# Intra-chunk product of a gated linear-attention kernel: one fp32 matmul becomes three fp32r passes, and a unit's q and gates share the old unit's buffer

**Profiler page.** How to read it: one execution, slowest core, us unless ns; L and a number is a source line. 1 busy time by engine, 2 the same in 40 slices (tenths; PEclk the granted TensorE clock), 3 DMA queues, 4 the chain that set the end, 5 groups by cost and what they waited for, 6 DMA issues and landing times. The chain is left out here.

```text
span 1905.2 us, 27497 instructions
## 1 busy us (share of the span) xinstructions
PE 1854.3 (97%) x8024; PEld 1406.9 (74%) x8024; DVE 1256.4 (66%) x2425; ACT 1086.4 (57%) x2124; POOL 1035.9 (54%) x858
## 2 busy tenths in 40 slices
PE   5989999999999999999999999999999999999996
PEld 4767777777777777777777777777777777777774
DVE  5576667676666666667677767666666666766663
ACT  4555566555555655565556555655565556555653
POOL 3345555555555555555566655555555555555564
PEclk9999999999999999999999999999999999999998
DMA  7322111111111111020343211111111102111112
GB/s 228 116 89 73 51 55 54 52 56 38 65 51 57 59 44 61 28 83 35 131 144 110 59 53 56 40 64 52 56 59 44 61 28 83 33 66 50 56 61 83
DMA packets 69594, 127.66 MB, mean 67 GB/s; under 512 B 7505, under 2 KB 8097, under 8 KB 69537
## 3 DMA queue, kind: packets, MB, share of 16 engines
q1 hardware_dynamic: 68880, 125.33, 20.3%
q0 software_dynamic: 656, 1.64, 0.3%
HBM read 114.10 MB, written 12.85 MB: 67 GB/s over the span
## 5 line engine op out<-in xcount | busy, mean ns | idle before, releaser
L469 PE MATMUL pO<-wh,yq 128*128 128x512 f32 (+1 forms) x1032 | 348.6, 398 | 5.9 <-POOL yq L1378 5.6
L1373 POOL TENSOR_TENSOR yw<-yw,s 128x512 f32<-128x512 f32 x128 | 165.7, 1294 | 276.5 <-ACT yw L767 276.5
L1378 POOL TENSOR_TENSOR yq<-yw,yq 128x512 fp32r<-128x512 f32 x128 | 183.4, 1433 | 199.4 <-ACT yq L767 199.4
L469 PE MATMUL pQ<-xh,wh 128*128 128x512 f32 x512 | 250.4, 489 | 0.0
L1046 DVE SCALAR_TENSOR_TENSOR dec<-pS,scal,dec 128x128 f32<-128x128 f32 x512 | 143.9, 343 | 159.5 <-PE pS L469 126.2
L767 ACT ACTIVATE yq<-yw 128x512 fp32r<-128x512 f32 x128 | 81.0, 633 | 286.4 <-DVE yw L1095 286.4
L767 ACT ACTIVATE pZ<-pY 128x512 f32<-128x512 f32 x128 | 74.5, 582 | 296.9 <-PE pY L469 296.9
L469 PEld LDWEIGHTS pO<-wh,yq 128*128 128x128 f32 (+1 forms) x1032 | 195.6, 190 | 52.4 <-issue 6.5
L469 PE MATMUL pG<-xh,wh 128*128 128x512 f32 x512 | 218.5, 427 | 0.0
L1353 POOL TENSOR_SCALAR_AFFINE_SELECT dec<-gb 128x512 f32<-128x512 f32 x128 | 84.2, 658 | 241.2 <-issue 131.0
L469 PE MATMUL pO<-wl,yq 128*128 128x512 f32 x512 | 203.4, 397 | 0.0
(11 more groups left out here) (185 smaller groups left out, 4102.8 us busy)
## 6 DMA issues: line engine op xcount, KB each, us to landing
raw<-wstream SPq DMA_DIRECT2D x224, 256.0 KB, 4.0
gb<-decay_rows SPq DMA_DIRECT2D x128, 256.0 KB, 3.5
acc<-x SPq DMA_DIRECT2D x16, 256.0 KB, 8.3
fg<-gate_layer SPq DMA_DIRECT2D x16, 256.0 KB, 2.9
fx<-x SPq DMA_DIRECT2D x16, 256.0 KB, 3.3
out<-fg SPq DMA_DIRECT2D x16, 256.0 KB, 2.1
x_hi<-xh SPq DMA_DIRECT2D x2, 1024.0 KB, 4.9
x_lo<-xl SPq DMA_DIRECT2D x2, 1024.0 KB, 7.4
```

Source lines behind the costliest of these rows:

```text
L469: return nc.tensor.matmul(o, l, r, start=start, stop=stop)
L1373: tt(heads(yw[:, :]), heads(yw[:, :]), chunk_of(s_v, s), ALU.mult).then_inc(g_t, 1)
L1378: tt(yl[:, :], yw[:, :], yh[:, :].bitcast(F32), ALU.subtract).then_inc(g_yl, 1)
```

**Timings so far.**

| What | Value |
|---|---|
| Median of 3 runs | 1906.57 us (1904.7 to 1907.3) |
| The profiled execution's own time | 1907.01 us |
| Its span in the profile | 1905.2 us |
| TensorE matmul (PE) busy | 1854.3 us, 97% |
| TensorE weight load (PEld) busy | 1406.9 us, 74% |
| VectorE (DVE) busy | 1256.4 us, 66% |
| ScalarE (ACT) busy | 1086.4 us, 57% |
| GpSimd (POOL) busy | 1035.9 us, 54% |
| Granted TensorE clock, mean of the span | 0.993 |

**Task.**

```python
scores = jnp.einsum('bhnid,bhnjd->bhnij', qc, kc)
decay = jnp.where(causal, jnp.exp(G[..., :, None] - G[..., None, :]), 0.0)
y_intra = jnp.einsum('bhnij,bhnjd->bhnid', scores * decay, xc)      # xc = v * dt
...
y_inter = jnp.einsum('bhnid,bhnde->bhnie', qc * jnp.exp(G)[..., None], prev)
y = (y_intra + y_inter).reshape(B, H, L, D).transpose(0, 2, 1, 3)
rms = jnp.sqrt(jnp.mean(jnp.square(y), axis=-1, keepdims=True) + RMS_EPS)
y = y / rms * gnorm_w
gate = (hidden_states @ Wg.T).reshape(B, L, H, D)
y = y * (gate * jax.nn.sigmoid(gate))
return y.reshape(B, L, H * D) @ Wo.T
```

**Modification.** The product of decayed scores and values becomes three fp32r passes. VectorE now writes the decayed scores back into pS. ScalarE copies them into dech (the high part), and VectorE subtracts to get decl. ScalarE copies the values a second time, into vh, and VectorE subtracts to get vl, once per unit. The GpSimd mask that refills dec for the next step now waits for the decay of the scores instead of for the product. To make room in SBUF, q32 and s32 are halved: the query head h of the new unit is written where chunk h of the old unit has just been used, and v32 has one buffer instead of two. ScalarE's copies of two output weight slabs in step 1 are moved behind the copy of y.

```diff
-        q32 = sb("q32", 2 * R * UNIT)
-        s32 = sb("s32", 2 * R * UNIT)
+        q32 = sb("q32", R * UNIT)
+        s32 = sb("s32", R * UNIT)
...
         def chunk_of(v, s):
-            return v[:, s // CU, :, (s % CU) * C:(s % CU + 1) * C]
+            return v[:, :, s, :] if s < CU else v[:, s - CU, :, :]
+
+        def head_of(v, par, h):
+            return v[:, h, :, :] if par == 0 else v[:, :, h, :]
...
             def scores(t, s, u):
...
-                pe.wait_ge(v_sf, after(t - 1))
+                pe.wait_ge(v_dl, after(t - 1))
...
             def attention(t, s, k, u):
-                pe.wait_ge(v_sf, after(t))
+                pe.wait_ge(a_dh, after(t)); pe.wait_ge(v_dl, after(t))
                 if s % CU == 0:
-                    pe.wait_ge(a_v, after(u))
+                    pe.wait_ge(a_v, after(u)); pe.wait_ge(v_vl, after(u))
                 pe.wait_ge(v_yg, after(t - 1))
-                intra = mm(pY[:, :], chunk(v32, s), dec[:, :], True, s == 0)
+                intra = mm3(pY[:, :], chunk(vh, s), chunk(vl, s), dech[:, :], decl[:, :], True, s == 0)
...
+            def scores_hi(t):
+                act.wait_ge(v_sf, after(t)); act.wait_ge(pe_y, after(t - 1))
+                f(dech[:, :], pS[:, :], ACT.Copy).then_inc(a_dh, 1)
...
             def values(u, usb, t, k):
...
-                f(v32[usb][:, :], pK[:, :], ACT.Copy).then_inc(a_v, 1)
+                f(v32[usb][:, :], pK[:, :], ACT.Copy)
+                f(vh[usb][:, :], pK[:, :], ACT.Copy).then_inc(a_v, 1)
...
                     if not (first and s == 0):
                         rms(t - 1)
+                    if nxt:
+                        exp_cum(t + 1, s + 1, T)
+                    if ahead and h == 3:
+                        values_t(un)
+                    scores_hi(t)
+                    if not (first and s == 0):
+                        y_hi(t - 1)
...
-                    last = stt(out=dec[:, c], in0=pS[:, c], scalar=scal_v[:, DT, s, h:h + 1], in1=dec[:, c],
+                    last = stt(out=pS[:, c], in0=pS[:, c], scalar=scal_v[:, DT, s, h:h + 1], in1=dec[:, c],
                                op0=ALU.mult, op1=ALU.mult)
...
+            def scores_lo(t):
+                dve.wait_ge(a_dh, after(t))
+                minus(decl[:, :], pS[:, :], dech[:, :]).then_inc(v_dl, 1)
+
+            def values_lo(u, usb):
+                dve.wait_ge(a_v, after(u))
+                minus(vl[usb][:, :], pK[:, :], vh[usb][:, :]).then_inc(v_vl, 1)
...
                     decayed_scores(t, s)
+                    if s % CU == 0:
+                        values_lo(U + s // CU, 0)
                     if not (first and s == 0):
                         gated(t - 1)
+                    scores_lo(t)
...
             def mask(c, par, T):
...
-                pool.wait_ge(pe_y, after(c - 1))
+                pool.wait_ge(v_sf, after(c - 1))
...
-            def q_sum(p, par, h):
+            def q_sum(p, par, h, free=None):
                 pool.wait_ge(v_rope, after(p))
-                tt(q_v[:, par, h, :], tq[:, :], tr[:, :], ALU.add).then_inc(g_q, 1)
+                if free is not None:
+                    pool.wait_ge(g_qe, after(free))
+                tt(head_of(q_v, par, h), chunks(tq[:, :]), chunks(tr[:, :]), ALU.add).then_inc(g_q, 1)
```

More of the change, by code:

```diff
@@ L138, in build @@
         kn = [sb(f"kn{i}", UNIT) for i in range(2)]
-        v32 = [sb(f"v32{i}", UNIT) for i in range(2)]
+        v32 = [sb("v32", UNIT)] * 2
+        vh = [sb("vh", UNIT, F32R)] * 2
+        vl = [sb("vl", UNIT, F32R)] * 2
+        dech = sb("dech", 512, F32R)
+        decl = sb("decl", 512, F32R)
         kr = sb("kr", UNIT)
@@ L152, in build @@
         xl_v = xl[:, :].rearrange("p (k t) -> p k t", k=KT)
-        q_v = q32[:, :].rearrange("p (u h t) -> p u h t", u=2, h=R)
-        s_v = s32[:, :].rearrange("p (u h t) -> p u h t", u=2, h=R)
+        q_v = q32[:, :].rearrange("p (a b t) -> p a b t", a=R, b=CU)
+        s_v = s32[:, :].rearrange("p (a b t) -> p a b t", a=R, b=CU)
         def slab(w, k):
@@ L159, in chunk_of, with chunks @@
         def chunk_of(v, s):
-            return v[:, s // CU, :, (s % CU) * C:(s % CU + 1) * C]
+            return v[:, :, s, :] if s < CU else v[:, s - CU, :, :]
+        def head_of(v, par, h):
+            return v[:, h, :, :] if par == 0 else v[:, :, h, :]
+        def chunks(t):
+            return t.rearrange("p (c t) -> p c t", c=CU)
         def chunk(t, s):
@@ L185, in build @@
         biasB = st32[:, :]
[L186 to L192, removed]
+        ashwin = fg[1][:, 0:KT * 2 * RANK].rearrange("p (k r) -> p k r", k=KT)
+        gateP = [fg[1][:, 256 + i * 16:272 + i * 16].rearrange("p (t b) -> p t b", t=NT) for i in range(BATCH)]
+        delta = fg[1][:, 288:320]
+        dtbB = fg[1][:, 320:352]
+        expA = fg[1][:, 352:384]
+        dtT = [q32[0:HEADS, i * 512:(i + 1) * 512] for i in range(4)]
+        soft = [s32[:, i * 512:(i + 1) * 512] for i in range(4)]
         stats = small[:, 0:12].rearrange("p (i c) -> p i c", i=2)
@@ L222, in build @@
         act_names = ("w_hi", "expg", "decay", "ysq", "ysq_hi", "vT", "v32", "kn", "ln_ss", "rms", "y_hi",
-                     "exp_gate", "ln_gate", "sigm")
-        (a_wh, a_eg, a_dec, a_y2, a_y2h, a_vT, a_v, a_kn, a_ln, a_r, a_yh, a_e, a_u, a_sg) = act_sems = [
+                     "exp_gate", "ln_gate", "sigm", "s_hi")
+        (a_wh, a_eg, a_dec, a_y2, a_y2h, a_vT, a_v, a_kn, a_ln, a_r, a_yh, a_e, a_u, a_sg, a_dh) = act_sems = [
             sem("act_" + n) for n in act_names]
         dve_names = ("scal", "negg", "s_decayed", "weighted", "rope", "w_lo", "acc", "krope", "state",
-                     "ysq_lo", "ygated", "gclamp")
-        (v_scal, v_neg, v_sf, v_vs, v_rope, w_lo_done, v_acc, v_kr, v_st, v_y2l, v_yg, v_gc) = dve_sems = [
+                     "ysq_lo", "ygated", "gclamp", "s_lo", "v_lo")
+        (v_scal, v_neg, v_sf, v_vs, v_rope, w_lo_done, v_acc, v_kr, v_st, v_y2l, v_yg, v_gc, v_dl, v_vl) = dve_sems = [
             sem("dve_" + n) for n in dve_names]
@@ L270, in nth @@
             return first_slabs.index(k)
-        gl_res = [kT[1], kn[1]]
+        gl_res = [fg[0], fx[0]]
         GL_OUT = TILES // 2 * 16
@@ L514, in keys @@
                     pe.wait_ge(w_lo_done, after(n))
-                pe.wait_ge(a_v, after(u - 1))
+                pe.wait_ge(a_v, after(u - 1)); pe.wait_ge(v_vl, after(u - 1))
                 project(pK, KEYS, usb, pe_kp)
@@ L869, in steps @@
                             w_hi(G, N, m, k)
[L870 to L875, removed]
                     if ahead and h == 2:
@@ L898, in steps @@
                     if ahead and h == 3:
-                        values(un, usb, t - CU, K + s - CU)
+                        values(un, usb, t, K + min(s, KEPT - 1))
                 if last:
@@ L1142, in steps @@
                     decayed_scores(t, s)
+                    if s % CU == 0:
+                        values_lo(U + s // CU, 0)
                     if not (first and s == 0):
                         gated(t - 1)
+                    scores_lo(t)
+                    if s < KEPT:
+                        weighted_values(K + s, s, U + s // CU)
                     if s == 1:
@@ L1147, in steps @@
                             w_lo(N + m, SLOT[m], k)
-                    if s < KEPT:
-                        weighted_values(K + s, s, U + s // CU)
                     if look:
@@ L1378, in y_lo, with silu @@
                 tt(yl[:, :], yw[:, :], yh[:, :].bitcast(F32), ALU.subtract).then_inc(g_yl, 1)
-            def silu(p, par, h):
+            def silu(p, par, h, free=None):
                 pool.wait_ge(a_sg, after(p))
-                tt(s_v[:, par, h, :], gcb[:, :], sg[:, :], ALU.mult).then_inc(g_silu, 1)
+                if free is not None:
+                    pool.wait_ge(g_t, after(free))
+                tt(head_of(s_v, par, h), chunks(gcb[:, :]), chunks(sg[:, :]), ALU.mult).then_inc(g_silu, 1)
             def finish(j, c):
@@ L1402, in steps @@
                     if not (last and s > CU):
-                        silu(t + CU - 1, 1 if 0 < s <= CU else 0, (s - 1) % CU)
+                        silu(t + CU - 1, 1 if 0 < s <= CU else 0, (s - 1) % CU,
+                             None if first and s == 0 else t - 1)
                     if not (first and s == 0):
@@ L1409, in steps @@
                         pool.wait_ge(pe_s, after(t - 1))
-                        q_sum(t + CU, usb, s % CU)
+                        q_sum(t + CU, usb, s % CU, t)
                     if nxt:
```

**Predicted.** TensorE alone was taken to bound the main loop. The sum was 1906.6 us, minus 23 saved by the passes, plus 1.5 for stalls, giving 1885 us, range 1879 to 1894 us.

**After the run.** New time over old: 1.0075, so slower.

The changed kernel is slower, by 0.75%: a median of 1921.44 us (1918.57 to 1923.95, 4 runs) against 1906.93 us (1904.7 to 1909.23) for the kernel before. The ratio is 1.0075, with a 95% interval of 1.006 to 1.009. The forecast was 1885 us.

A forecast was written before the change was run, and what follows sets the result against it.

The forecast's parts named there:

- TensorE sets the pace: Main loop, 1050 to 1800 us: TensorE busy all 750 us at full clock, VectorE 505, ScalarE 436, GpSimd 416 us.
- Three passes cost 0.69 us against 0.87 us, 0.18 us a step: Product of decayed scores and values on TensorE: three fp32r passes replace the fp32 product, saving 0.18 us a step.
- The gain of 23 us in all: TensorE's stream over the whole run: 128 steps, each saving 0.18 us, save 23 us.
- The earlier mask gives GpSimd more room: GpSimd's mask in each step: making it earlier was claimed to give GpSimd more room; no size given.
- VectorE's additions lie on an engine with room: Per step a 0.69 us subtraction, per unit one more; VectorE goes from about two thirds busy to about 73%.
- The tightest place: Product in a group's first step: low part ready just when TensorE arrives; stalls in 16 such steps, 1 to 3 us.
- The strongest other way: Product in every step: its chain ends after TensorE arrives, 0.25 us stall in 128 steps, 1916 us; chance of slower 0.04.
- Buffers written in place cost nothing: Buffers written in place only reuse what was read a step earlier, so they should cost nothing.

**Why the prediction was wrong.**

**The main cause.** The kernel became 14.5 us slower because TensorE came to wait before the sum of squares, in steps 2 and 4 of each group of eight. In those steps VectorE makes the low part of the squares behind the low parts of three weight slabs. The change made GpSimd's mask wait for the decay of the scores instead of the product; GpSimd's next two operations, the query sum and the decayed queries, then fell onto the three subtractions, which went from 1.9 us (step 2) and 2.35 us (step 4) to 4.09 us. VectorE's own new subtractions, which made the three start later, added to it. With the mask's wait alone put back the kernel took 1901.7 us instead of 1921.4; with only the three subtractions of these steps moved behind the squares and the gate clamp, and all else kept, it took 1892.1 us, 14.8 us below the kernel before.

**TensorE sets the pace: right.** It was busy for 750 of 750 us before, and what changed the time was its waits, 10 us in the same window after.

**Three passes cost 0.69 us against 0.87 us, 0.18 us a step: right.** In the changed kernel the product holds TensorE for 0.68 us, and steps without a wait are 0.17 to 0.19 us shorter; only the first step of a group gains less, mostly 0.07 to 0.09 us. The Trainium skill, in FP8 and Floating Point Precision, section TensorE Precision Notes, says that true fp32 takes four passes through the array; the trace agrees roughly, with 0.87 us against 0.23 us for one fp32r pass of the same size, 3.8 times as long.

**The gain of 23 us in all: made, and lost again.** By the steps that did not wait, a steady group should have become 1.33 us shorter (with the subtractions behind the squares it became 1.32 us shorter); it became 0.36 us longer, so the waits cost 1.7 us a group, about 27 us over 16 groups. Another 5 us went in the two groups where one sequence turns into the other: VectorE and GpSimd have the output product and sum on top there, and one step became 2.47 us longer. The first step of the run became 1.64 us longer, since the product waits 2.70 us for the low part of the scores where it waited 1.29 us.

**"The earlier mask gives GpSimd more room": this step failed.** It was read as a release off the critical path, without asking what GpSimd's next operations would meet. In the kernel before, with only the early mask, a buffer for it and the shared buffers, and without a new VectorE instruction, the three subtractions took 4.1 us too; that kernel took 1909.6 us, 2.6 us more than before. So the early mask alone uses up the 2.0 us of slack of the squares, and VectorE's later start turns the rest into a wait.

**"VectorE's additions lie on an engine with room": this step failed too.** VectorE was 66% busy, and the forecast was about 73%; it came to 75%, since old instructions became longer. But the share was no guide: the slack ran out in two of eight steps. With the added subtractions left out the changed kernel took 1906.6 us, 14.9 us less. About half of that came in step 2. In step 4 the three subtractions started only 0.2 to 0.3 us earlier, as VectorE then waited for GpSimd's gate. In the trace ScalarE's second copy of the values (0.59 us) stands ahead of its scaling of y, and the gate starts 0.56 us later than before; no run took that copy out by itself. The two causes overlap: 19.7 us for the mask, 14.9 us for the low parts, 28.4 us for both (1893.1 us), not 34.6.

**The tightest place: the wrong one.** The forecast looked for it at the product in a group's first step, where the chain of rms, GpSimd gate, gating and low part should end just as TensorE arrives. The chain was followed rightly: in a steady group the low part of the scores is ready 4.89 us after the scores and the product starts at 5.00 us. It costs about 0.1 us a group, as the first step gains 0.17 to 0.20 us when the low parts are left out, against 0.07 to 0.09. That is within the 1 to 3 us that the forecast set aside. Longer waits for this chain come only in the run's first step and its last, short steps (2.8 to 3.3 us, where TensorE waited 2.15 us for the gated y before). The queue behind it in VectorE's order (weighted values, rope, three slabs, squares) was not followed to its own deadline, though the kernel before had only 2.0 us of slack there in step 4. The strongest other way was named with 1916 us, with a stall at the product in every step, and not at the squares; that its number lies near the 1921.4 us measured is chance.

**Buffers written in place cost nothing: right.** Alone on the kernel before they gave 1906.5 us, ratio 0.9995 (0.9985 to 1.0005).

**Open.** With the mask's wait put back and the low parts of scores and values left out the kernel took 1893.1 us and not 1885. Some 7 of these 8 us lie in three single steps at the turn of the sequences and in the group behind it. They were not taken apart by a run. Their traces show the three subtractions at 3.4, 4.1 and 4.5 us, in the first an output operation of 1.76 us between them and the squares, and in the second also some 1.6 us of a lower granted clock behind a wait of 1.85 us.

**What to carry to other kernels.**

When a change releases an off-path engine earlier, follow what that engine does next and lay it over the other engines' timeline: here one wait, which let the mask start 1.0 us earlier in step 4 (5.93 instead of 6.96 us after the scores), was worth 19.7 us. When it adds work to an engine, follow that engine's order to every result that the bottleneck waits for, in the fullest step and not in the average one; the product nearest to the change lost 0.1 us in a group, the squares, eight VectorE instructions behind the new subtraction, lost 1.7 us. A result with a near deadline (the squares) goes ahead of bulk work with a far one (weights for later steps): with that alone the change gave the ratio 0.9922.

**What the runs showed of the hardware.**

VectorE subtractions with both inputs in SBUF and GpSimd operations that read SBUF do not overlap freely. Three subtractions of 128x512 take 1.90 us alone and 4.09 to 4.10 us beside two GpSimd operations, in three different kernels; the GpSimd operations go from 1.29 us to 1.74 to 1.79 us. A single one of these subtractions ranges over a factor of 2.6 in the changed kernel (min, median and max in ns, from 400 to 800 us):

```profile
L1052 DVE TENSOR_TENSOR wl<-raw,wh x52: 681/904/1790, 411.8 to 795.9; 128x512 fp32r<-128x512 f32 x52
L1052 DVE TENSOR_TENSOR sq<-pZ,sq x30: 676/691/693, 401.7 to 797.6; 128x512 fp32r<-128x512 f32 x30
```

The same subtraction with one input from PSUM (sq, from pZ) keeps its 0.69 us throughout, also where it runs beside a GpSimd operation: in the kernel before all 102 of them between 400 and 1800 us that the trace lists singly do, at 0.68 to 0.69 us. The times fit engines that take turns by whole instructions, which no run here tested by itself: the three cost 2.2 us more, nearly the 2.6 us that the two GpSimd operations take alone. The Trainium skill, in SBUF — State Buffer, section Who interferes with whom, says that a VectorE instruction with two SBUF inputs contends with a GpSimd instruction that reads SBUF, and that the shared port pair is an exclusive lock; the 4.09 us against 1.90 us agree, as does the steady 0.69 us with one input from PSUM.

I had also not expected that taking work off VectorE can move it into a new collision: with the low parts left out, its weighted values in step 4 took 1.28 us instead of 0.69, and most of the time freed in that step was gone.

A single wait of TensorE can cost more than its length. With the mask's wait put back and the low parts left out it waited 1.85 us once, at the full granted clock before, and the granted clock over the 3 us behind the wait was 0.58, part of it at the lower of its two levels (1.2 GHz): passes started 0.43 us apart instead of 0.23. Behind a wait of 1.35 us in the same step of the changed kernel the clock stayed at 1.00.
